# LayerNorm sums moved from VectorE to ScalarE, products with C dealt anew in a Mamba layer with feed-forward

### What does this kernel compute?

```python
# x: (4, 1024, 256) f32; DI = 512, 16 states, 4 taps, feed-forward width 1024
def mamba(x):
    xc, z = split(x @ in_proj_w.T)
    u = silu(causal_conv(xc, conv_w) + conv_b)
    dt_low, B, C = split(u @ x_proj_w.T)                   # 16, 16, 16
    delta = softplus(dt_low @ dt_proj_w.T + 2 * dt_proj_b)
    A = -exp(A_log)
    state = exp(delta * A) * state + delta * B * u         # scan over the 1024 steps, 16 states
    y = sum_over_states(state * C) + u * D
    return (y * silu(z)) @ out_proj_w.T
def layernorm(x): return (x - mean(x)) / sqrt(var(x) + 1e-5)   # over 256
x = layernorm(x + mamba(x))
x = layernorm(x + relu(x @ w1 + b1) @ w2 + b2)
```

### What does the change do?

The sums of both LayerNorms go from VectorE (bn_stats, bn_aggr) to ScalarE, whose PSUM copies now add up each row and whose Square adds up the squared deviations into rs. GpSimd multiplies 6 of 16 states by C instead of 7. The ring of dbu goes from 3 to 4 buffers and that of gd from 4 to 6. In the last unit the final transposes of y and the last output product use dA banks, and that product waits for the gates pair by pair. The rows of the last two units get a list of places each, and nearly all other places are new.

```diff
-DA_RING, DB_RING, H_RING, GD_RING, GG_RING, B_RING, C_RING = 3, 3, 2, 4, 2, 4, 4
-
-
-POOL_STATES = (0, 2, 4, 6, 8, 10, 12), (0, 2, 4, 6, 8, 10, 12)
-
-
-
-X_PE, X_ACT = (1, 2, 4, 11), (3, 3, 16, 17)
-CONV_PE, U_ACT = (2, 2, 2, 2, 11, 12, 15, 15), (8, 8, 20, 24)
-XD_PE, XD_ACT = (17, 17), 28
-DT_PE, DT_ACT = (27, 34, 38, 39), (31, 35, 36, 39, 39, 40, 44, 46, 47, 47, 48, 51)
-DT_DVE, LN_ACT, DELTA_DVE = (35, 39, 39, 41, 48, 49, 49, 50), (52, 52), (50, 50, 50, 51)
-DU_GP = (54, 55, 55, 62)
-FIRST_X_PE, FIRST_X_ACT = (1, 7, 7, 15), (9, 9, 14, 16)
+DA_RING, DB_RING, H_RING, GD_RING, GG_RING, B_RING, C_RING = 3, 4, 2, 6, 2, 4, 4
+
+
+POOL_STATES = (0, 3, 5, 8, 10, 13), (0, 3, 5, 8, 10, 13)
+
+
+
+X_PE, X_ACT = (1, 1, 3, 9), (4, 4, 11, 15)
+CONV_PE, U_ACT = (1, 1, 2, 2, 4, 5, 11, 14), (9, 13, 19, 23)
+XD_PE, XD_ACT = (14, 17), 25
+DT_PE, DT_ACT = (24, 28, 32, 37), (36, 36, 36, 37, 40, 42, 42, 42, 45, 46, 47, 49)
+DT_DVE, LN_ACT, DELTA_DVE = (35, 36, 41, 43, 44, 49, 49, 49), (52, 52), (50, 50, 51, 52)
+DU_GP = (54, 54, 54, 58)
+FIRST_X_PE, FIRST_X_ACT = (2, 3, 3, 10), (1, 2, 8, 13)
 FIRST_TAP_DVE = (0, 1, 2)
-FIRST_CONV_PE, FIRST_U_ACT = (15, 15), (12, 25, 28, 28)
-FIRST_DT_PE, FIRST_DT_ACT = (19, 22, 44, 47), (40, 42, 43, 43, 48, 52, 64, 64, 64, 64, 65, 65)
-FIRST_DT_DVE, FIRST_LN_ACT, FIRST_DELTA_DVE = (8, 8, 10, 18, 62, 64, 65, 65), (52, 65), (23, 43, 65, 65)
-FIRST_DU_GP = (21, 36, 69, 69)
+FIRST_CONV_PE, FIRST_U_ACT = (12, 12), (7, 13, 14, 20)
+FIRST_DT_PE, FIRST_DT_ACT = (28, 37, 39, 56), (25, 27, 27, 27, 38, 40, 48, 52, 63, 51, 57, 63)
+FIRST_DT_DVE, FIRST_LN_ACT, FIRST_DELTA_DVE = (8, 10, 15, 17, 40, 41, 44, 44), (41, 65), (19, 29, 48, 48)
+FIRST_DU_GP = (20, 38, 67, 95)
 
...
-Z_PE, Z_ACT = (23, 23, 50, 55), (30, 30, 59, 63)
-LAST_Z_PE, LAST_Z_ACT = (5, 11, 19, 30), (23, 30, 39, 39)
-
-UD_ACT, OPEN_PE, EV_ACT = (-10, 4), 3, (38, 38)
-YT_PE, GATE_DVE = (35, 37), (41, 42)
+Z_PE, Z_ACT = (20, 22, 51, 54), (32, 32, 55, 61)
+LAST_Z_PE, LAST_Z_ACT = (4, 14, 16, 23), (23, 23, 30, 35)
+
+UD_ACT, OPEN_PE, EV_ACT = (-18, -16), 3, (38, 40)
+YT_PE, GATE_DVE = (35, 36), (43, 44)
 ACC_VE, ACC_POOL = 1, 4
 
-O_PE, R1_DVE, POW1_GP, N1_ACT = ((8, 8), (14, 15)), ((16, 19), (29, 30)), (23, 34), ((24, 25, 26), (34, 41, 42))
-LAST_O_PE, LAST_R1_DVE = ((-22, -20), (13, 14)), ((-15, -13), (29, 31))
-LAST_POW1_GP, LAST_N1_ACT = (-8, 9), ((-8, -8, -8), (21, 22, 25))
-T_PE, T_ACT = (22, 38), ((28, 28, 28), (44, 45, 46))
-F1_PE, F1_ACT = ((25, 27, 28, 30), (43, 43, 47, 50)), ((30, 31, 34, 36), (47, 50, 52, 55))
-F2_PE, R2_DVE = ((34, 34, 34, 34), (52, 54, 59, 60)), ((46, 47), (64, 79))
-POW2_GP, N2_ACT, OUT_SP = (53, 86), ((60, 61, 62), (108, 110, 112)), (61, 116)
-E1_ACT, LAST_E1_ACT, E2_ACT = (15, 25), (-14, 18), (41, 64)
-M1_ACT, LAST_M1_ACT, M2_ACT = (21, 32), (-11, 21), (49, 81)
-
-SHIFTS = (16, -33, -2)
+O_PE, POW1_GP, N1_ACT = ((12, 13), (18, 18)), (26, 42), ((26, 29, 29), (45, 45, 45))
+T_PE, T_ACT = (21, 37), ((30, 30, 30), (46, 46, 46))
+F1_PE, F1_ACT = ((23, 24, 28, 31), (41, 43, 45, 53)), ((32, 35, 36, 37), (48, 51, 52, 56))
+F2_PE = ((32, 32, 34, 34), (54, 54, 57, 60))
+POW2_GP, N2_ACT, OUT_SP = (75, 92), ((77, 78, 90), (105, 121, 124)), (90, 123)
+E1_ACT, E2_ACT = (21, 28), (44, 66)
+V1_ACT = ((24, 24, 24), (28, 37, 37))
+V2_ACT = ((62, 66, 68), (70, 75, 76))
+
+END_O_PE = ((7, 7), (9, 9), (39, 39), (70, 71))
+END_E1_ACT = (16, 20, 51, 88)
+END_V1_ACT = ((16, 16, 17), (21, 26, 27), (54, 57, 62), (90, 92, 97))
+END_V2_ACT = ((43, 48, 61), (70, 80, 84), (109, 116, 117), (125, 125, 126))
...
+END_OUT_SP = (76, 92, 101, 116)
...
-def due_rows(s, q, tasks, last=None):
+def due_rows(s, q, tasks, end):
 
     found = []
     for w in (s - 2, s - 1, s):
         for p in range(2) if 0 <= w < UNITS else ():
-            special = 2 * w + p - (2 * LAST - 1)
-            if last and w == LAST:
-                slots = last[p]
-            elif last is None and special >= 0:
-                slots = [at + SHIFTS[special] for at in tasks[0]]
+            if w < LAST - 1:
+                slots, at = tasks[p], QS * (s - 1 - w) + q
             else:
-                slots = tasks[p]
-            found += [(w, p, c) for c, at in enumerate(slots) if QS * (s - 1 - w) + q == at]
+                slots, at = end[2 * (w - LAST + 1) + p], QS * (s - LAST) + q
+            found += [(w, p, c) for c, slot in enumerate(slots) if slot == at]
     return found
...
         def yt_bank(g, half, b):
 
-            return pa[:] if g == LAST and half and b else pb[:]
+            return dA[:, b, :] if g == LAST and half else pb[:]
+
+        def o_bank(w, p):
+
+            return dA[:, 2, :] if (w, p) == (LAST, 1) else pb[:]
 
...
-            def moments(mv, nm, rs, s_eps):
-
-                nc.scalar.activation(nm, mv[:, :, 0], ACT.Copy, scale=-1.0)
-                nc.scalar.activation(rs, mv[:, :, 1], ACT.Identity, bias=eps[:, 0:1]).then_inc(s_eps, 1)
+            def copy_rows(rows, bank, sums, s_e):
+
+                for t in range(2):
+                    nc.scalar.activation(rows[:, t, :], bank[:, t * DM:(t + 1) * DM], ACT.Copy,
+                                         accum_out=sums[:, t:t + 1]).then_inc(s_e, 1)
+
+            def deviations(rows, nm, rs, s_var):
+
+                for t in range(2):
+                    nc.scalar.activation(dev[:, t, :], rows[:, t, :], ACT.Square, bias=nm[:, t:t + 1],
+                                         accum_out=rs[:, t:t + 1]).then_inc(s_var, 1)
 
...
+            act.wait_ge(s_const, 4)
             act.dma_start(winT[:, :, 0:DI], winT_d.rearrange("(c p) n -> p c n", p=P)[:, :, 0:DI]).then_inc(s_win, 16)
...
-                    for w, p, _ in due_rows(s, q, single(E1_ACT), single(LAST_E1_ACT)):
+                    for w, p, _ in due_rows(s, q, single(E1_ACT), single(END_E1_ACT)):
                         m = 2 * w + p
                         act.wait_ge(s_o, m + 1)
                         if m >= 2:
                             act.wait_ge(s_tp, m - 1)
-                        nc.scalar.activation(x1[:, p].rearrange("p t m -> p (t m)"), pb[:], ACT.Copy).then_inc(s_e1, 1)
-                    for w, p, _ in due_rows(s, q, single(E2_ACT)):
+                        copy_rows(x1[:, p], o_bank(w, p), sum1[:, p], s_e1)
+                    for w, p, _ in due_rows(s, q, single(E2_ACT), single(END_E2_ACT)):
                         m = 2 * w + p
                         act.wait_ge(s_f2, m + 1)
                         if w:
                             act.wait_ge(s_out[p], 16 * w)
-                        nc.scalar.activation(y2[:, p].rearrange("p t m -> p (t m)"), f2_bank(w, p),
-                                             ACT.Copy).then_inc(s_e2, 1)
-                    for w, p, _ in due_rows(s, q, single(M1_ACT), single(LAST_M1_ACT)):
-                        act.wait_ge(s_var1, 2 * (2 * w + p + 1))
-                        moments(mv1[:, p], nm1[:, p], rs1[:, p], s_eps1)
...
-                    for w, p, part in due_rows(s, q, N1_ACT, LAST_N1_ACT):
+                        copy_rows(y2[:, p], f2_bank(w, p), sum2[:, p], s_e2)
+                    for w, p, part in due_rows(s, q, V1_ACT, END_V1_ACT):
+                        m = 2 * w + p
+                        if part == 0:
+                            act.wait_ge(s_e1, 2 * m + 2)
+                            nc.scalar.activation(nm1[:, p], sum1[:, p], ACT.Copy,
+                                                 scale=-1.0 / DM).then_inc(s_mean1, 1)
+                        elif part == 1:
+                            act.wait_ge(s_mean1, m + 1)
+                            deviations(x1[:, p], nm1[:, p], rs1[:, p], s_var1)
+                        else:
+                            act.wait_ge(s_var1, 2 * m + 2)
+                            nc.scalar.activation(rs1[:, p], rs1[:, p], ACT.Identity, bias=eps[:, 0:1],
+                                                 scale=1.0 / DM).then_inc(s_eps1, 1)
...
+                    for w, p, part in due_rows(s, q, N1_ACT, END_N1_ACT):
...
-            def row_stats(src, stats, s_st):
-
-                for t in range(2):
-                    nc.vector.bn_stats(stats[:, t, :], src[:, t, :]).then_inc(s_st, 1)
-
-            def row_moments(stats, mv, s_var):
-
-                for t in range(2):
-                    nc.vector.bn_aggr(mv[:, t, :], stats[:, t, :]).then_inc(s_var, 1)
-
...
-                    for w, p, part in due_rows(s, q, R1_DVE, LAST_R1_DVE):
-                        m = 2 * w + p
-                        if part == 0:
-                            dve.wait_ge(s_e1, m + 1)
-                            row_stats(x1[:, p], stats1[:, p], s_st1)
-                        else:
-                            dve.wait_ge(s_st1, 2 * m + 2)
-                            row_moments(stats1[:, p], mv1[:, p], s_var1)
...
-                        if g == LAST and half and b:
-                            pe.wait_ge(s_hid, WT * (2 * g + 1))
-                        elif b:
```

(118 more changed lines are left out.)

### What did one profiled run look like?

One profiled execution on the slowest core, in us unless ns is written; L12 is line 12 of the kernel. 1 busy time (PEld: TensorE's weight loads), 2 busy tenths in 40 slices (PEclk: granted clock), 3 DMA queues, 4 the chain that ended last, 5 costly groups with the idle time before them and its releaser, 6 DMA issues. The chain is left out here.

```text
span 1017.3 us, 14513 instructions
## 1 busy us (share of the span) xinstructions
PE 880.5 (87%) x4410; PEld 638.5 (63%) x4410; DVE 898.7 (88%) x1298; ACT 816.1 (80%) x1490; POOL 920.4 (90%) x447
## 2 busy tenths in 40 slices
PE   7488659997999989997999979998899976979966
PEld 3155435675766766676766766667666854758855
DVE  3589999999998999989998999989998999999920
ACT  3878777889879988798878989798878898598833
POOL 2699999989999999999999999999999999999900
PEclk9599779999999999999999999999999998979998
DMA  6445434535454545455445444535453543222200
GB/s 222 127 137 182 165 135 153 183 132 162 155 166 167 169 135 174 149 167 164 158 139 183 155 139 165 186 131 183 128 181 128 170 154 100 68 80 67 60 21 21
DMA packets 87580, 143.96 MB, mean 142 GB/s; under 512 B 11088, under 2 KB 24912, under 8 KB 87504
## 3 DMA queue, kind: packets, MB, share of 16 engines
q1 hardware_dynamic: 87232, 142.53, 42.9%
q10 hardware_dynamic: 272, 0.52, 0.1%
HBM read 138.30 MB, written 4.72 MB: 141 GB/s over the span
## 5 line engine op out<-in xcount | busy, mean ns | idle before, releaser
L437 POOL TENSOR_TENSOR dbu<-du,bbc 128x1024 f32<-128x1024 f32 x224 | 526.9, 2380 | 0.1
L539 ACT ACTIVATE dA<-delta,A 128x512 f32<-128x512 f32 x448 | 301.6, 687 | 75.0 <-DVE gd L763 58.6
L450 POOL TENSOR_TENSOR gg<-h,cbc 128x1024 f32<-128x1024 f32 x112 | 266.4, 2378 | 3.6 <-DVE h L735 2.1
L735 DVE TENSOR_TENSOR_SCAN dA<-dA,dbu 128x512 f32<-128x512 f32 x144 | 169.6, 1212 | 16.5 <-POOL dbu L437 9.9
L838 PE MATMUL y<-ident,gd 128*128 128x128 f32 x1152 | 170.9, 278 | 15.4 <-DVE gd L763 12.8
L763 DVE TENSOR_TENSOR gd<-dA,cbc 128x512 f32<-128x512 f32 x252 | 165.1, 676 | 0.9 <-PE y L838 0.9
L838 PEld LDWEIGHTS y<-ident,gd 128*128 128x128 f32 x1152 | 135.7, 143 | 34.0 <-DVE gd L763 20.1
L735 DVE TENSOR_TENSOR_SCAN dA<-dA,state,dbu 128x512 f32<-128x512 f32 x108 | 133.8, 1272 | 9.3 <-ACT dA L539 6.6
L735 DVE TENSOR_TENSOR_SCAN h<-dA,dbu 128x512 f32<-128x512 f32 x112 | 132.3, 1206 | 8.3 <-ACT dA L539 8.0
L838 PEld LDWEIGHTS y<-ident,gg 128*128 128x128 f32 x896 | 106.8, 145 | 22.5 <-issue 18.8
L838 PE MATMUL y<-ident,gg 128*128 128x128 f32 x896 | 119.5, 278 | 0.7 <-POOL gg L450 0.7
(11 more groups left out here) (146 smaller groups left out, 1376.6 us busy)
## 6 DMA issues: line engine op xcount, KB each, us to landing
bbc<-bc_rows SPq DMA_DIRECT2D x224, 256.0 KB, 3.6
cbc<-bc_rows SPq DMA_DIRECT2D x224, 256.0 KB, 3.5
xT<-in_xT SPq DMA_DIRECT2D x8, 512.0 KB, 5.4
xz<-in_xT SPq DMA_DIRECT2D x8, 512.0 KB, 5.1
out<-y SPq DMA_DIRECT2D x16, 256.0 KB, 2.2
bbc<-bc_rows SPq DMA_DIRECT2D x32, 128.0 KB, 3.0
cbc<-bc_rows SPq DMA_DIRECT2D x32, 128.0 KB, 3.0
w<-in_w SPq DMA_DIRECT2D x2, 1024.0 KB, 7.8
```

The costliest lines, as they stand in the source:

```text
L437: nc.gpsimd.tensor_tensor(dbu[:, t % DB_RING, :].rearrange("p (a l) -> p a l", a=2), du[:, slot_of(s, 2 * half)], bbc[:, t % B_RING, :].un ...
L450: nc.gpsimd.tensor_tensor(gg[:, j % GG_RING, :].rearrange("p (a l) -> p a l", a=parts), h[:, j % H_RING, :].rearrange("p (a l) -> p a l", ...
L539: nc.scalar.activation(dA[:, i % DA_RING, :], delta[:, slot_of(s, k), b, :], ACT.Exp, scale=A[:, k, n:n + 1]).then_inc(s_da, 1)
L735: nc.vector.tensor_tensor_scan(out, a0, d0, 0.0 if first else state[:, KT * n + k:KT * n + k + 1], ALU.mult, ALU.add).then_inc(s_scan, 1)
```

### How fast was the old version?

| | |
|---|---|
| median of 3 runs | 1020.75 us (1020.17 to 1021.15) |
| profiled execution | 1019.47 us, span 1017.3 us |
| GpSimd busy | 920.4 us (90%) |
| VectorE busy | 898.7 us (88%) |
| TensorE busy | 880.5 us (87%) |
| ScalarE busy | 816.1 us (80%) |
| granted TensorE clock, mean | 0.949 |

### What was expected?

The prediction took GpSimd to set the pace, with the other engines close behind. From 1020.75 us it took 14 for the run's steady gain and 3 for the end, giving about 1004 us, range 988 to 1023.

### Did it help?

The kernel now needs 1.7% less time.

The kernel takes 1003.62 us (median of 4 runs, 1002.78 to 1004.14) against 1020.95 us before in the same session; the ratio is 0.9825, with a 95% interval of 0.9807 to 0.9844.

A forecast was written before the change was run, and what follows sets the result against it.

The forecast's parts named there:

- GpSimd sets the pace: Steady stretch, 200 to 800 us: GpSimd, busy 587.6 of 600 us, was taken as the limit, the others waiting a little.
- The steady stretch: From 200 to 800 us: a gain of about 10 us in 600 was credited.
- the whole run 14 us: Whole run, apart from the end: the gain of about 10 us in 600 was taken as 14 us.
- The reserve that was held back: Steady stretch: under half the bound's fall credited, since with three dA banks each ScalarE burst reaches VectorE at once.
- the fall of the bound: Steady stretch: the bound was to fall from 588 to 562 us in 600, 4%.
- four engines would then stand level: Steady stretch, per 600 us: GpSimd about 562, VectorE 562, TensorE 558, ScalarE 555 or more.
- ScalarE's growth: Whole run: ScalarE's busy time was to grow by 60 us or more, from 816.
- The table loads: ScalarE: SiLU places no longer in pairs, estimated at two more loads of 1.28 us in seven units, 18 us.
- The copies: ScalarE: 64 squared rows added, 32 wide copies split; 0.47 us per 128x256, 0.59 per 128x512: 30 + 11 us.
- The read of each sum: ScalarE: reading each row's sum was to come on top of the other added work, with no price given.
- The end: Behind the last scans: last y transposes go to free banks, output product follows gates pair by pair; 3 us credited.
- The strongest other side: Nearly full ScalarE delays dA, VectorE's idle 34 us in 600 become 45, run ends at 1030 us; slower given 0.12.

### Why the time came out as predicted, and where the reasoning was wrong

The predicted time, 1004 us, is 0.4 us from the measured 1003.62, but the step that carried the argument was wrong.

**The step that failed: "GpSimd sets the pace".** It was read from busy shares: of a unit (512 of the 4096 rows, 116.3 us in the steady part) GpSimd was busy 98% and VectorE 95%. With 4.3 us of GpSimd's work per unit left out of the kernel before and no instruction moved, the time stayed at 1021.11 us. With 14.8 us of VectorE's LayerNorm statistics left out instead and GpSimd at its full load, it fell to 1013.36 us. With both left out it was 1011.92 us, and a steady unit took 115.4 us against 115.5 with the statistics alone. So in the kernel before GpSimd's work alone was not the limit, and hardly the next one behind it. What is left is the work and the order of VectorE, ScalarE and TensorE together: with GpSimd given room, VectorE waited for ScalarE's dA and for TensorE's sums of y. Which of the three holds the unit at 115.4 us was not shown.

**The main cause of the gain** is that VectorE, the engine all others hand work to, gets through its part sooner, because the LayerNorm statistics left it and because it waits less. The first half of this is measured by itself: cutting the statistics short in the old order gave 7.5 of the 17.3 us, for 14.8 us of the 30.7 us of statistics that the change takes off. Part of that can come from what waits for the statistics (ScalarE, and GpSimd's step on their result) and not from VectorE's time; it does not need GpSimd, since with GpSimd given room the steady units gained as much. The rest is an account and not a separate test: from the start of unit 1 to the last scan the time went from 812.3 us (157.0 to 969.3) to 799.0 us (156.7 to 955.7), of which VectorE's own work is 3.8 us (770.9 to 767.1 over these stretches) and its idle time 9.5 us (41.4 to 31.9). GpSimd's waits changed with it: from 270 to 720 us it waited 7.4 us for the result of the statistics before and 0.5 us after.

Moving one state from GpSimd to VectorE cost VectorE 21 us (28 + 4 more products) and bought no time from the old order. In the new order GpSimd's lower load was needed: with 36 us of idle products added to GpSimd the kernel after took 1018.36 us, 14.7 more. What part of the 9.5 us of idle time each new place gave was not separated. Nor were two parts of the change put back in the kernel after, the ring of gd and the statistics on VectorE. The old share of states in the new order took 1051.08 us, the new share in the old order 1088.91 us.

**The steady stretch, 10 us in 600 forecast.** Measured 6.3 us in four units of 465.3, which is 8.1 in 600. For the whole run 14 us were forecast ahead of the end, and the span up to the last scan fell by 13.6. The reserve that was held back because ScalarE would fill up is real: with the squares of the kernel after cut to one column the four units fell by a further 6.1 us and the kernel to 991.89 us. The forecast took under half of the fall of the bound, from GpSimd's 588 us to 562 in 600. That four engines would then stand level came true: from 200 to 800 us GpSimd and VectorE are busy 573 us each, TensorE 565 and ScalarE 562. But the bound that the 10 us were taken from was not what held the kernel before, so that this term came close was luck.

**ScalarE's growth, 60 us or more.** Measured 58. The table loads were as reckoned, 14 x 1.28 = 18 us. The copies were cheaper than assumed, 0.37 us and not 0.47 for 128x256. The read of each sum, which the forecast left unpriced, adds about 0.09 us, as a square with its read against a pair of hid rows without reads shows in the timeline of ScalarE after:

```profile
331.20 0.82 ACT L712 ACTIVATE hid<-pb,b 128x256 f32<-128x256 f32 x2
...
386.04 0.50 ACT L499 ACTIVATE dev<-y,nm 128x256 f32<-128x256 f32 x1
386.44 0.20 ACT L499 ACTIVATION_READ_ACCUMULATOR dev<-y,nm 128x1 f32 x1
386.53 0.50 ACT L499 ACTIVATE dev<-y,nm 128x256 f32<-128x256 f32 x1
...
395.34 0.69 ACT L560 ACTIVATE dA<-delta,A 128x512 f32<-128x512 f32 x1
396.05 1.28 ACT L608 ACT_TABLE_LOAD   x1
397.35 0.69 ACT L608 ACTIVATE u<-pa,convb 128x512 f32<-128x512 f32 x1
```

The next square starts 0.49 us behind the first, with the read of the sum 0.40 us behind it. Two hid rows of the same size and no read last 0.47 us each on average, but 0.82 us together, so each overlaps the one behind it by about 0.1 us. The read takes up the 0.09 us in which the next instruction could have run. For 128 reads that is about 12 us, an estimate from these rows; the cheaper copies outweigh it in part. The Trainium skill, page "ScalarE: Activation LUTs", section "What ACT_TABLE_LOAD costs", gives 186 ns + 0.833 ns per element and 93 ns for an operand by pointer, which makes 492 ns for a square of 256 elements with one such operand, an estimate. The trace agrees: the 64 squares are recorded at 492 to 522 ns. The same section gives about 2.66 us for a change of table, 1.28 us of load and the rest a drain. Here the trace has the 1.28 us of load, with 0.02 us on each side (396.05 to 397.35), and the measurement decides: by the page's figure the 14 loads would have cost 37 us, an estimate.

**The end, 3 us forecast.** Measured 2.8 us behind the last scan, for the stated reason: the last transposes of y no longer wait for the copy of the earlier rows (they start 7.0 us behind the last scan instead of 11.6), and the feed-forward products they jumped over come later.

**Not foreseen:** the first scan comes 6.8 us later, and unit 0 is 7.1 us shorter. More of delta is finished ahead of the first scan, so the two cancel in the start of unit 1; a look at only one of them would have misled.

**The strongest other side, 1030 us by a full ScalarE,** did not come: VectorE's waits for dA stayed at about 15 us in 450, with ScalarE 8 points busier, and VectorE's idle time from 200 to 800 us fell from 34 to 27 us instead of rising to 45.

### What carries over to other kernels?

Where four engines run at 86 to 98% in rings of two or three buffers, the busiest one is a candidate and not a verdict. Cut its work without moving an instruction (fewer columns of the same operations) and see whether the time moves, and do the same for the engine that all others hand work to. Here cutting the work of the engine at 98% was worth nothing, and cutting the statistics on the one at 95% was worth half a microsecond per microsecond. Look also at who waits for the result of what is cut: a shorter step can pay because its engine is freed or because its result comes sooner. A load that cost nothing in one order can cost in another, as GpSimd's did. Test the share of work between engines only together with an order made for it, since either alone cost 47 to 68 us here, about three to four times the whole gain of 17.

### What did the runs show of the hardware that was not expected?

Each sum of a row on ScalarE comes with a read that is recorded at 0.19 us and costs about 0.09: squares of 128x256 with their sums start 0.49 us apart, where the read begins 0.40 us behind its square. A change of table with its load cost 1.28 us here with 0.02 us on each side, as the trace at 396 us shows.

GpSimd's product over 876 columns took 2.05 us against 2.38 for 1024. That is 2.2 ns for each column left out, against 2.3 ns per column for the whole of either.
